# Decoder layer on 8 cores: cross-attention scores computed a second time with the keys stationary, in place of turning the probabilities

### What is the reference?

```python
x = layernorm(x + self_attention(x))       # latent K/V, causal, 16 heads
# cross-attention, the part that changes
q = x @ Wq + bq;  k, v = split(ctx @ Wkv + bkv)
rel    = |arange(375)[None, :] - arange(112)[:, None] - 263|
scores = q @ k.T / 4 - slope[h] * rel      # slope[h] = 2 ** (-(h + 1) / 2)
x = layernorm(x + softmax(scores) @ v @ Wo + bo)
# router over 8 experts, top 2, all experts computed and merged
probs = softmax(x @ router_w.T)
x = layernorm(x + sum over the top 2 of (expert_out + prob) * weight)
```

### Which lines change?

Cross scores are still made with the queries stationary, with bias, and their row minimum taken, but the 112x375 result of that pass (`lowered_x`) is no longer used: only the minimum is, written to a column of a tile `lows`. `lows` is turned on TensorE once per two quads, and VectorE adds it to the head's queries as extra rows (`queries_strips`), in the 16 rows of the strip that belong to the strip's other head. The keys are spread by 8 DMAs per batch into strips whose extra rows hold ones and the keys' positions (`spread_keys`, `strips_filled`). `scores_turned` multiplies them with the keys stationary (32 x 128 stationary, 112 columns moving, plain float32, 12 per quad), so that the scores, less their maximum and with the linear part of the bias, come out with keys on partitions. ScalarE takes the exps from PSUM straight into `probsT_x`; for the last 119 keys, where the distance changes its sign, GpSimd multiplies them by a table of exps of the bias (`near_cross`). The turning and its copies are gone. The self-attention buffers share memory with the expert weights, so these are loaded only after the last self-attention product. All lists, the banks and the order of loads are new; the weights of the two outputs are loaded apart.

```diff
-        causal_sb = sb("causal_sb", [T, T])
         alibi_sb = sb("alibi_sb", [T, HEADS, KEYS])
+        steps_sb = sb("steps_sb", [P, PAST])
+        lows = sb("lows", [T, HALF, P])
+        near_sb = sb("near_sb", [NEAR, HEADS, T])
...
+        with ExitStack() as early:
+            def first(name, shape):
+                return early.enter_context(nc.sbuf_tensor(name, shape, F32))
+
+            xT = [first(f"xT{p}", [P, HALF, 2 * T]) for p in range(2)]
+            wq = first("wq", [P, HALF, C])
+            wku = first("wku", [P, 2 * C])
+            causal_sb = first("causal_sb", [T, T])
+            latT = [first(f"latT{p}", [P, 2 * T]) for p in range(2)]
+            q_s = [first(f"q_s{p}", [P, 2, HALF, 2 * T]) for p in range(2)]
+            k_s = [first(f"k_s{p}", [P, HALF, 2 * T]) for p in range(2)]
+            v_s = [first(f"v_s{p}", [T, HEADS, 2 * D]) for p in range(2)]
+            probs_s = [first(f"probs_s{r}", [T, QCOLS]) for r in range(STRIPS)]
+            probsT_s = first("probsT_s", [T, STRIPS, QCOLS])
+        w_stage = [sb(f"w_stage{k}", [P, HALF, 2 * C]) for k in range(2)]
         wexp = split("wexp", [P, HALF, EXPERTS * C])
-
...
-        nmax_x = sb("nmax_x", [T, 3, STRIPS])
-        probs_x = [sb(f"probs_x{p}", [T, STRIPS, KEYS]) for p in range(3)]
-        probsT_x = [sb(f"probsT_x{p}", [P, NC, QCOLS]) for p in range(2)]
+        lowered_x = [sb(f"lowered_x{p}", [T, KEYS]) for p in range(3)]
+        probsT_x = [sb(f"probsT_x{p}", [P, NC, QCOLS]) for p in range(3)]
...
+            def spread_keys(b):
+
+                sp.wait_ge(s["kx_sb"], (b + 1) * HALF)
+                sp.wait_ge(s["strips_filled"], min(b, 1) + 1)
+                since(sp, s["scoresT_x_mm"], (b - 1) * HEADS)
+                for head in range(2):
+                    for r in range(STRIPS):
+                        row = STRIP * r + D * head
+                        sp.dma_start(k_strips[b % 2][row:row + D, :, head, 0:KEYS], k_x[row:row + D, :, 0:KEYS])\
+                            .then_inc(keys_spread, 16)
+
             def stage_weights(k):
                 if k == 0:
-                    sp.wait_ge(s["lat_mm"], 2)
-                    sp.wait_ge(s["qs_mm"], 2)
+                    sp.wait_ge(s["pv_s_mm"], nb)
                 since(sp, s["weights_lo"], k - 1)
                 sp.dma_start(w_stage[k % 2][:], w_staged[k]).then_inc(staged[k % 2], 16)
...
-                (load_columns,), (load_keys,), (after, "columns"), (load_queries,), (load_causal,),
-                (after, "xT"), (load_ctx, 0), (load_kv,), (after, "keys"), (load_xT, 1), (load_outs,),
-                (load_bias_rows,), (load_x, 0), (load_ctx, 1), (load_alibi, 0), (load_x, 1), (load_alibi, 1),
-                (load_alibi, 2), (load_x, 2), (load_alibi, 3), (load_ctx, 2), (load_x, 3), (stage_weights, 0),
-                (stage_weights, 1), (load_ctx, 3), (stage_weights, 2), (stage_weights, 3), (store, 0), (store, 1),
-                (store, 2), (store, 3),
+                (load_causal,), (load_columns,), (load_queries,), (load_steps,), (load_x, 0), (load_keys,), (load_kv,),
+                (load_ctx, 0), (after, "xT"), (load_bias_rows,), (load_cross,), (load_x, 1), (load_alibi, 0),
+                (load_ctx, 1), (spread_keys, 0), (load_outs,), (load_alibi, 1), (load_near,), (load_ctx, 2),
+                (load_slopes,), (load_alibi, 2), (load_x, 2), (spread_keys, 1), (load_x, 3), (load_alibi, 3),
+                (after, "keys"), (load_ctx, 3), (spread_keys, 2), (stage_weights, 0), (stage_weights, 1),
+                (stage_weights, 2), (spread_keys, 3), (stage_weights, 3), (store, 0), (store, 1), (store, 2),
+                (store, 3),
             ):
...
-            def turned_cross(b, j, c):
-                quad = b * QUADS + j
-                pe.wait_ge(s["probs_x_sb"], (quad + 1) * STRIPS)
-                k0, kn = CHUNKS[c]
-                dst = take(("tx", b, j, c), *taken_by("x", quad * NC + c))
-                for r in range(STRIPS):
-                    mm = pe.transpose(dst[0:kn, r * T:(r + 1) * T], probs_x[quad % 3][:, r, k0:k0 + kn],
-                                      eye_f[0:T, 0:T])
-                mm.then_inc(s["turned_x_mm"], 1)
+            def lows_turned(b, m):
+
+                pe.wait_ge(s["lowered_x_sb"], (b * QUADS + 2 * m + 2) * STRIPS)
+                dst = take(("lows", b, m), s["q_strips_sb"], b * QUADS + 2 * m + 2)
+                pe.transpose(dst[:, 0:T], lows[0:T, m, :], eye_f[0:T, 0:T]).then_inc(s["lows_mm"], 1)
+
+            def scores_turned(b, j):
+                if b == 0 and j == 0:
+                    pe.wait_ge(s["strip_ends"], 2)
+                if j == 0:
+                    pe.wait_ge(keys_spread, (b + 1) * 2 * STRIPS * 16)
+                pe.wait_ge(s["q_strips_sb"], b * QUADS + j + 1)
+                n = (b * QUADS + j) * STRIPS
+                dst = [take(("st", b, j, r), s["probs_x_sb"], n + r + 1) for r in range(STRIPS)]
+                for c in range(NC):
+                    for r in range(STRIPS):
+                        m, row, head = place(j, r)
+                        mm = pe.matmul(dst[r][:, c * T:(c + 1) * T],
+                                       k_strips[b % 2][row:row + STRIP, m, head, c * P:(c + 1) * P],
+                                       q_strips[b % 2][row:row + STRIP, j, :], start=True, stop=True)
+                        if c == NC - 1:
+                            mm.then_inc(s["scoresT_x_mm"], 1)
 
             def weighted_cross(b, j):
                 quad = b * QUADS + j
                 if j == 0:
                     pe.wait_ge(s["vx_sb"], (b + 1) * NC)
                     take(("ot", b), s["o_x_sb"], b + 1)
-                all_taken(pe, "x", (quad + 1) * NC)
+                pe.wait_ge(s["probs_x_sb"], (quad + 1) * STRIPS)
                 for c, (k0, kn) in enumerate(CHUNKS):
+                    if c == NC - 1:
+                        pe.wait_ge(s["near_x_sb"], quad + 1)
                     for r in range(STRIPS):
                         m, row, head = place(j, r)
                         mm = pe.matmul(held["ot", b][row:row + STRIP, j * T:(j + 1) * T],
                                        v_x[b % 2][0:kn, c, m * HEADS // 2 + 2 * r + head, :],
-                                       probsT_x[quad % 2][0:kn, c, r * T:(r + 1) * T],
+                                       probsT_x[quad % 3][0:kn, c, r * T:(r + 1) * T],
                                        start=(c == 0), stop=(c == NC - 1))
                 mm.then_inc(s["pv_x_mm"], 1)
 
                     .then_inc(s["moe_mm"], 1)
 
...
-                (weighted_self, 3), (weighted_cross, 0, 0), (att_self_turned, 2), (scores_cross, 0, 3),
-                (out_self_turned, 3), (out_self, 2), (turned_cross, 0, 1, 0), (keys_cross, 3, 0),
-                (turned_cross, 0, 1, 1), (keys_cross, 3, 1), (turned_cross, 0, 1, 2), (att_self_turned, 3),
-                (scores_cross, 1, 0), (turned_cross, 0, 2, 0), (weighted_cross, 0, 1), (turned_cross, 0, 2, 1),
-                (x1_turned, 2), (turned_cross, 0, 2, 2), (out_self, 3), (queries_cross, 2),
...
+                (latent, 0), (queries_self, 0), (keys_self, 0), (latent, 1), (values_self, 0), (scores_self, 0),
...
+                (scores_turned, 0, 0), (turned_self, 3, 1), (lows_turned, 0, 1), (scores_cross, 1, 0),
+                (scores_turned, 0, 1), (out_self, 2), (values_self, 3), (turned_self, 3, 2), (scores_cross, 1, 1),
+                (scores_turned, 0, 2), (turned_self, 3, 3), (weighted_cross, 0, 0), (scores_turned, 0, 3),
+                (weighted_cross, 0, 1), (scores_cross, 1, 2), (weighted_cross, 0, 2), (weighted_self, 3),
+                (weighted_cross, 0, 3), (scores_cross, 1, 3), (out_cross_turned, 0), (out_self_turned, 3),
+                (x1_turned, 2), (lows_turned, 1, 0), (values_cross, 2, 0), (att_cross_turned, 0), (queries_cross, 2),
+                (values_cross, 2, 1), (att_self_turned, 3), (scores_turned, 1, 0), (out_self, 3),
...
+            def strips_filled(p):
+                if p == 0:
+                    awaited(act, "steps")
+                for head in range(2):
+                    mark = marks[:, 3 * head:3 * head + 3]
+                    nc.scalar.activation(k_strips[p][:, :, head, 0:PAST],
+                                         steps_sb[:].unsqueeze(1).broadcast_to([P, HALF, PAST]), ACT.Identity,
+                                         bias=mark[:, 0:1], scale=mark[:, 1:2])
+                    last = nc.scalar.activation(k_strips[p][:, :, head, PAST:KEYS],
+                                                steps_sb[:, 0:NEAR].unsqueeze(1).broadcast_to([P, HALF, NEAR]),
+                                                ACT.Identity, bias=mark[:, 2:3], scale=0.0)
+                last.then_inc(s["strips_filled"], 1)
+
             def exps_cross(b, j, r):
                 quad = b * QUADS + j
-                act.wait_ge(s["lowered_x_sb"], quad * STRIPS + r + 1)
```

(157 more changed lines are left out.)

297 lines of the change are left out of this document (132 added, 165 removed), and 66 rows, old and new, of the table BANKS.

### What did one profiled run look like?

One profiled execution on the slowest core, in us unless ns is written; L12 is line 12 of the kernel. 1 busy time (PEld: TensorE's weight loads), 2 busy tenths in 40 slices (PEclk: granted clock), 3 DMA queues, 4 the chain that ended last, 5 costly groups with the idle time before them and its releaser, 6 DMA issues.

```text
span 151.4 us, 4163 instructions; the slowest of 8 cores (146.5 to 151.4 us)
## 1 busy us (share of the span) xinstructions
PE 136.9 (90%) x1458; PEld 105.8 (70%) x1458; DVE 107.0 (71%) x448; ACT 93.4 (62%) x210; POOL 64.8 (43%) x93
## 2 busy tenths in 40 slices
PE   6539969999999999999999999999999999799920
PEld 2239648797876787677878778777878777577700
DVE  1003541967939998878895878799778768989892
ACT  3101398563899799997979789797998532102000
POOL 8400298685999896963509100101022301330401
PEclk9955999999999999999999999999999999999995
DMA  3589999966000640000000000000000001001011
GB/s 85 111 205 267 297 261 265 234 169 269 0 2 4 214 167 4 2 4 0 0 4 4 2 4 2 4 0 0 4 0 6 0 0 30 1 4 30 2 30 30
DMA packets 3972, 10.29 MB, mean 68 GB/s; under 512 B 576, under 2 KB 1856, under 8 KB 3952
## 3 DMA queue, kind: packets, MB, share of 16 engines
q1 hardware_dynamic: 3808, 9.80, 23.4%
q10 hardware_dynamic: 144, 0.23, 0.7%
HBM read 9.57 MB, written 0.46 MB: 66 GB/s over the span
## 4 chain that ended last, share of the span: by engine, by line
PE 79%; issue 8%; DMA 6%; ACT 2%; POOL 2%; DVE 1%; POOLq 0%; DVEq 0%
PE bank L368 24%; PE bank L530 15%; PE bank L375 8%; PE bank L519 7%; PE bank L543 7%; PE bank L447 4%; DMA columns_sb<-in_columns_dram 3%; PE bank L437 3%; DMA wq<-in_w_queries_dram 3%; PE bank L356 3%; PE bank L458 2%; PE bank L362 2%; PE bank L418 1%; PE bank L426 1%; ACT L685 1%
## 5 line engine op out<-in xcount | busy, mean ns | idle before, releaser
L733 ACT ACTIVATE probs_x<-probs_x,nmax_x 112x375 f32<-112x375 f32 x64 | 34.9, 605 | 0.4 <-DVE nmax_x L915 0.4
L915 DVE CUSTOM_DVE_ANT_0 probs_x<-bank,alibi_sb 112x375 f32<-112x375 f32 x64 | 31.8, 545 | 4.8 <-PE bank L519 4.1
L530 PE MATMUL bank<-columns_sb,probs_x 112*128 112x112 f32 (+1 forms) x192 | 27.6, 269 | 0.0
L530 PEld LDWEIGHTS bank<-columns_sb,probs_x 112*128 112x128 f32 (+1 forms) x192 | 21.5, 155 | 5.9 <-issue 3.7
L1093 POOL TENSOR_TENSOR rstd<-veps,minus_half 112x1 f32<-112x1 f32 x12 | 6.8, 564 | 43.7 <-DVE veps L883 43.7
L650 ACT ACTIVATE probsT_x<-bank 128x448 f32<-128x448 f32 (+1 forms) x36 | 19.2, 545 | 7.4 <-PE bank L530 7.3
L1110 POOL TENSOR_TENSOR probs_s<-probs_s,nmax_s 112x448 f32<-112x448 f32 x16 | 14.5, 935 | 14.4 <-DVE nmax_s L853 14.4
L853 DVE CUSTOM_DVE_ANT_0 probs_s<-bank,causal_sb 112x112 f32<-112x112 f32 x64 | 12.8, 268 | 5.1 <-PE bank L437 5.1
L375 PE MATMUL bank<-wexp_hi,x2T_lo 128*112 128x512 f32 x32 | 13.3, 417 | 0.0
L368 PE MATMUL bank<-xwkv,ctxT 128*128 128x256 f32 (+1 forms) x48 | 12.7, 386 | 0.0
L375 PE MATMUL bank<-wexp_lo,x2T_hi 128*112 128x512 f32 x32 | 12.6, 395 | 0.0
(11 more groups left out here) (120 smaller groups left out, 279.4 us busy)
## 6 DMA issues: line engine op xcount, KB each, us to landing
alibi_sb<-in_alibi_dram SPq DMA_DIRECT2D x4, 656.2 KB, 16.2
w_stage<-in_w_staged_dram SPq DMA_DIRECT2D x4, 512.0 KB, 4.9
ctxT<-in_ctx_turned_dram SPq DMA_DIRECT2D x4, 375.0 KB, 5.5
w_outs_sb<-in_w_outs_dram SPq DMA_DIRECT2D x1, 768.0 KB, 10.4
xwkv<-in_w_kv_dram SPq DMA_DIRECT2D x1, 512.0 KB, 7.8
x_in<-in_x_dram SPq DMA_DIRECT2D x4, 112.0 KB, 11.7
out_dram<-y SPq DMA_DIRECT2D x4, 112.0 KB, 1.8
wku<-in_w_keys_dram SPq DMA_DIRECT2D x1, 256.0 KB, 5.3
```

What stands on the lines that cost most here:

```text
L530: mm = pe.transpose(dst[0:kn, r * T:(r + 1) * T], probs_x[quad % 3][:, r, k0:k0 + kn], eye_f[0:T, 0:T])
L733: nc.scalar.activation(probs_x[quad % 3][:, r, :], probs_x[quad % 3][:, r, :], ACT.Exp, bias=nmax_x[:, quad % 3, r:r + 1], scale=-1.0).the ...
L915: nc.vector.tensor_tensor_reduce(out=probs_x[quad % 3][:, r, :], in0=held["sx", b, j, r][0:T, 0:KEYS], in1=alibi_sb[:, STRIPS * j + r, :], ...
```

### What were the times without the change?

| | |
|---|---|
| time, median of 3 runs | 151.96 us (151.71 to 152.22) |
| profiled execution: its own time, span of its slowest core | 153.16 us, 151.4 us |
| TensorE busy | 136.9 us (90%) |
| VectorE busy | 107.0 us (71%) |
| ScalarE busy | 93.4 us (62%) |
| GpSimd busy | 64.8 us (43%) |
| chain that ended last | PE 79%, issue 8%, DMA 6%, ACT 2%, POOL 2% |

### What happened to the run time?

Slower: a run takes 12.3% more time than it did.

The changed kernel takes 172.02 us (median of 10 runs, 169.76 to 174.33) against 152.83 (151.71 to 154.15) for the kernel before: a ratio of 1.1228, 95% interval 1.1158 to 1.1298. It is 19 us slower, where 139 us was forecast.

What follows compares the result with a forecast made beforehand. The prediction took TensorE, busy 20.00 of 20.00 us from 100 to 120, to bound the kernel where the change acts. Its sum was 151.96 - 13.9 (TensorE) - 1 (start) + 2 (gaps) = 139 us, range 133.5 to 144.5.

Steps and rivals of the forecast that it cites:

- a microsecond off it comes off the end: From 100 to 120 us, TensorE busy 20.00 of 20.00 us; time saved there shortens the kernel if VectorE keeps up.
- GpSimd was busy only 3.26 us of 20 there: From 100 to 120 us: room for GpSimd's 16 new passes of 448 columns, some 15 us at 0.935 us each.
- the other engines don't take this back: In the full stretch, ScalarE, VectorE and GpSimd with their changed work leave TensorE's 13.9 us gain standing.
- the forecast's terms: VectorE's work: loses 7.5 us of copies, gains 16 small passes, an estimated 4 us.
- 1 us was counted as gained: At the start, queries' weights no longer wait behind the columns, for which TensorE idled 2.6 us; 1 us counted.
- TensorE's gain was forecast as 13.9 us: In TensorE's full stretch: 27.6 us of transposes less 12.6 for new products and 1.1 for turned minima.
- The term for the transposes: On TensorE, the change takes away 192 transposes, 27.6 us of busy time.
- sized at 12.6 us by the self scores' row: On TensorE, 192 new products at 0.066 us a call, as the self scores, four strips side by side.
- the forecast's rival for a slower kernel: New TensorE products don't overlap across strips: 27.6 us, plus 1.1 and 2 to 3 of waits, about 155; slower 0.05.
- The 2 us for gaps: New gaps: VectorE near 90% busy and two more hand-overs from maximum to weighted values; 2 us added.

### Why was the prediction wrong?

**The forecast had TensorE setting the time where the change acts, so that a microsecond off it comes off the end: true of the kernel before, no longer of the one after.** From 100 to 120 us TensorE was busy 20.00 us of 20 before and 14.44 after.

**The main cause of the slowdown is GpSimd's new work, the multiplications by the bias table (`near_cross`), which the prediction called harmless because GpSimd was busy only 3.26 us of 20 there.** With the 16 multiplications left out the kernel took 159.1 us instead of 172.0. With multiplications of the same shape started at the same points (0.93 us each instead of 1.14), but their result unused and nobody waiting for it, it took 171.3: the load counts, not the hand-over. The failed step is "the other engines don't take this back". VectorE's layernorms and its copies of two indices can stand still while GpSimd works. A copy of 112x2 numbers took 5.11 us and a layernorm 4.55, against 0.17 and 0.41 undisturbed; VectorE was busy 117.2 us where the forecast's terms give 103.5, and TensorE stood 4.5 and 3.5 us behind two such stalls. When GpSimd was made to wait for these steps, the layernorms came down to 412 ns and the time by 4.4 us, to 167.6; with the loads reordered as well, the same waits brought 164.5 down to 159.9.

The 3.26 us were also the wrong stock to start from: the change itself moved GpSimd's four pieces of the expert weights (2.4 us each) from 43.7 to 63.6 us, where they began before, to 89.8 to 128.7, and both long stalls lie in runs of such a piece and multiplications. Without the multiplications a layernorm still took 2.37 us beside one of them. No run put these pieces elsewhere, so their own share stays open.

How much of the other 8.5 us of the 12.9 is VectorE's standing and how much GpSimd's own queue is not separated either: the waits that freed VectorE delayed the multiplications, for which TensorE then stood 4.9 us. In the slowest cores the waits for GpSimd's own results were as long with the multiplications as without (VectorE 3.2 and 3.2 us for the layernorms of `x`, ScalarE 4.4 and 4.3 us), which speaks for VectorE's standing as the greater part; no run shows it alone.

The Trainium skill's page "SBUF — State Buffer", section "SBUF: two separate sides", calls the port pair of VectorE and GpSimd an exclusive lock and not shared bandwidth, held for a full instruction. The trace agrees that the loser stands still; but the 5.11 us went on across the joints of GpSimd's instructions at 106.5, 107.6 and 109.9 us, until its run ended, and here the measurement decides. In three other places VectorE was let in at the first joint.

**The start: 1 us was counted as gained; some 4 were lost, and about 4 more behind it.** The first self scores of the eight cores began at 17.0 to 19.7 us, and at 10.8 to 15.8 before. The forecast looked at the queries' weights, which did come sooner. It left 1 us of that gain because ScalarE fills the key strips before the first latent tile; but ScalarE could not fill before the positions had landed (10.7 us in one core), and filled for 2.2 us, so that in seven cores TensorE stood 3.2 to 4.8 us for that tile. No run moved the filling. Nor did the forecast follow the second half of the turned inputs, which was issued only after the columns had landed, behind ten other loads, while the order put a product that needs it ahead of the first scores: in the slowest core TensorE stood 6.0 us for it, elsewhere at most 2.5. And it didn't see that the queue that issues the loads waits until 25 us to spread the keys, so that the third batch's input and the slopes were issued only behind that. With nothing but the order of loads changed the kernel took 164.5 us, 7.6 less.

**TensorE's gain was forecast as 13.9 us; some 6 are there.** The term for the transposes was mis-sized. Their 27.6 us is busy time, in which each piece counts to its modelled end; from the start of a group of four transposes to the start of what follows it was 0.45 us on average, 21.7 us for the 48 groups. The new products were sized at 12.6 us by the self scores' row, close to what they take: 0.87 us from start to start for the 12 of a quad, 16 x 0.87 = 13.9. They do run side by side in the four strips, so the forecast's rival for a slower kernel, that they would not (155 us), isn't why the time rose. Two neighbours in the kernel before, start and length, and one place in the kernel with changed loads and without `near_cross`:

```profile
85.23 0.55 PE L530 MATMUL bank<-columns_sb,probs_x 112*128 112x112 f32 x4
85.71 0.78 PE L543 MATMUL bank<-probsT_x,v_x 128*32 128x112 f32 x24
```

```profile
86.60 0.26 PE L560 MATMUL bank<-columns_sb,lows 112*128 112x112 f32 x1
86.79 1.36 PE L588 MATMUL bank<-probsT_x,v_x 128*32 128x112 f32 x48
```

The transposes show 0.55 us busy and are followed 0.48 us later. A turned `lows`, the tile of minima, takes 0.19, at that rate 1.5 us for 8. That leaves 21.7 - 13.9 - 1.5 = 6.3 us.

**Where those 6 went.** With the loads reordered and `near_cross` left out the kernel took 152.7 us, as long as before. In the slowest cores, from VectorE's first rows of self-attention to the start of its last layernorm, it took 147.98 - 33.09 = 114.9 us and the kernel before 148.74 - 29.47 = 119.3: 4.4 us are gained there, and 3.6 lost ahead of it, in the start. The medians of all eight cores say the same: 114.9 against 120.4, 5.5 gained, and a beginning at 30.1 instead of 25.9 us, 4.2 lost.

**The 2 us for gaps were far too few,** and the clock added to them. The mean granted clock of the cores in the profiled executions was 0.91 to 0.95 after, 0.965 to 0.995 before; behind the hole of 4.5 us it was 0.50 for some 4 us, and four products took 1.07 us there that take 0.60 at 1.00.

### What carries over to other kernels?

An engine's idle time is not free room when another engine's instructions stand still beside it. Before work goes to GpSimd, look in the trace for VectorE instructions that are longer beside GpSimd's than alone (here a layernorm's last pass and a copy), and give each of them the whole run of GpSimd's work as its possible length. Take GpSimd's load from the order of the new kernel, not of the old one. Size what is taken off a pipelined TensorE from start to start and not by busy time. And a new in-order step that waits, on a queue that also issues loads, is to be priced by all the loads behind it.

### What was not expected of the hardware?

- VectorE's wait can last until GpSimd's back-to-back run ends, and not only until its current instruction does: 5.11 us for a copy of 112x2 numbers across four GpSimd instructions, 4.55 us for a layernorm across three. Not always: the layernorms from 53.95, 73.28 and 97.92 us were let in behind one GpSimd instruction, though another followed it at once.
- Not every read of SBUF by VectorE waits. The statistics pass over the same 112x256 numbers from 91.61 us took 0.43 us in the middle of a GpSimd piece of 2.37 us, as it does with GpSimd idle; the pass that finds the largest logits took 0.17 us either way.
- Replacing the layernorm's pass and the copy by forms with two SBUF inputs changes next to nothing (1538 ns and 1626 ns against 1426 and 1636), while VectorE's pass over PSUM and the bias table keeps its length: 545 ns before, 543 after.
- A TensorE hole of 4.5 us was followed by products at the lower clock level (granted clock 0.50), 1.07 us instead of 0.60 for four of the same shape. In the later hole of 3.5 us the clock was still 1.00 until 133 us, and 0.50 from 134 to 136.
